# Attention and gated layer in float32 parts: the group loops of phase 2 written out on four engines

## The edit

Every group of phase 2 is written out, one after another, on TensorE, ScalarE, VectorE and the SyncE queue. The helper with the loop becomes a plain Python loop at build time, and so does TensorE's. The groups, their order, the waits and the buffers stay as they are; the counts that a wait compares with become constants. Phases 1 and 3 and GpSimd keep their loops.

```diff
-        def phase2_groups(eng, body, first, last):
-
-            t0, t1 = -(-first // RING3), last // RING3
-            for g in range(first, min(t0 * RING3, last)):
-                body(g // RING3, g % RING3, g)
-            with eng.Fori(t0, t1) as t:
-                for r in range(RING3):
-                    body(t, r, t * RING3 + r)
-            for g in range(t1 * RING3, last):
+        def phase2_groups(body, first, last):
+
+            for g in range(first, last):
                 body(g // RING3, g % RING3, g)
...
-            phase2_groups(sp, move_group, 1, NG - 2)
+            phase2_groups(move_group, 1, NG - 2)
...
-            for g in range(RING3):
-                group(0, g, g, g, 2)
-            whole = (NG - 2) // RING3
-            with pe.Fori(1, whole) as t:
-                for r in range(RING3):
-                    group(t, r, t * RING3 + r, 1, 2)
-            for g in range(whole * RING3, NG):
-                group(g // RING3, g % RING3, g, 1, NG - 1 - g)
+            for g in range(NG):
+                group(g // RING3, g % RING3, g, min(g, 1), NG - 1 - g)
...
-            phase2_groups(act, exponentials, 1, NG)
+            phase2_groups(exponentials, 1, NG)
...
-            phase2_groups(dve, maxima, 2, NG)
+            phase2_groups(maxima, 2, NG)
```

## The program it belongs to

```python
x = L0_attn_x                                   # (4, 1024, 256) float32
xn = _layernorm(x, axis=-1)
x = x + _L0_attn_ref(xn, Wq, Wk, Wv, Wo, bo) + _L0_ffn_ref(xn, lut, gate_idx, up_idx, down_idx)

def _L0_attn_ref(x, Wq, Wk, Wv, Wo, bo):        # 16 heads of 16 columns
    q, k, v = ((x @ W).reshape(b, s, H, DH) for W in (Wq, Wk, Wv))
    scores = jnp.einsum('bqhd,bkhd->bhqk', q, k)
    scores = jnp.where(causal, scores, -jnp.inf)
    attn = jax.nn.softmax(scores / np.sqrt(DH).astype(np.float32), axis=-1)
    return jnp.einsum('bhqk,bkhd->bqhd', attn, v).reshape(b, s, D_OUT) @ Wo + bo

def _L0_ffn_ref(x, lut, gate_idx, up_idx, down_idx):   # 256 -> 688 -> 256, 16 weight values
    gate, up = _ghost_linear(x, gate_idx, lut), _ghost_linear(x, up_idx, lut)
    return _ghost_linear(jax.nn.silu(gate) * up, down_idx, lut)
```

## The kernel as it stood

| what | value |
|---|---|
| time, median of 3 | 859.35 us (859.29 to 860.97) |
| the profiled execution, time | 860.0 us |
| its span, first to last instruction | 858.2 us |
| mean granted clock of TensorE | 0.941 |
| TensorE, matmul, busy | 754.2 us, 88% |
| VectorE busy | 535.8 us, 62% |
| GpSimd busy | 483.4 us, 56% |
| ScalarE busy | 432.9 us, 50% |

### Profiler output for the unedited kernel

How to read it: one execution, slowest core, us unless ns; L and a number is a source line. 1 busy time by engine, 2 the same in 40 slices (tenths; PEclk the granted TensorE clock), 3 DMA queues, 4 the chain that set the end, 5 groups by cost and what they waited for, 6 DMA issues and landing times.

```text
span 858.2 us, 19071 instructions
## 1 busy us (share of the span) xinstructions
PE 754.2 (88%) x6880; PEld 505.6 (59%) x6880; DVE 535.8 (62%) x646; ACT 432.9 (50%) x790; POOL 483.4 (56%) x180
## 2 busy tenths in 40 slices
PE   0899587989988997988789997998889999999998
PEld 0788454544445444444345454454448889988897
DVE  2576759777777773777657774787405545554443
ACT  1355120666676673676556764677763322333222
POOL 7111999999999999999999910000003223332130
PEclk9999675799999996899979997999999999999999
DMA  6699993663366244066244256160005443244400
GB/s 207 219 385 403 312 347 88 122 113 50 66 112 99 53 79 96 21 112 112 41 78 71 63 94 102 30 96 28 29 30 150 150 134 103 85 132 147 140 31 25
DMA packets 72035, 102.06 MB, mean 119 GB/s; under 512 B 24544, under 2 KB 47376, under 8 KB 71952
## 3 DMA queue, kind: packets, MB, share of 16 engines
q1 hardware_dynamic: 68784, 97.80, 45.2%
q10 hardware_dynamic: 3168, 3.15, 1.1%
HBM read 58.09 MB, written 42.21 MB: 117 GB/s over the span
## 4 chain that ended last, share of the span: by engine, by line
PE 72%; DVE 10%; ACT 7%; issue 5%; DMA 3%; POOL 2%; SPq 0%; ACTq 0%; DVEq 0%; POOLq 0%
PE ps L507 27%; PE ps L652 17%; PE ps L561 15%; DVE mx L925 7%; ACT ering L801 6%; PE ps L572 6%; PE ps L553 6%; DMA xin<-in_L_attn_x 2%; DVE xn L862 2%; POOL kst L1015 1%; DMA per_sum<-one_over_sums 1%; PE ps L516 1%; POOL rstd L1025 0%; PE ps L638 0%; DVE hid_lo L950 0%
## 5 line engine op out<-in xcount | busy, mean ns | idle before, releaser
L925 DVE TENSOR_REDUCE mx<-ps 128x2 f32<-128x1024 f32 (+2 forms) x320 | 349.1, 1115 | 128.9 <-PE ps L561 66.0
L801 ACT ACTIVATE ering<-ps 128x512 f32<-128x512 f32 x576 | 308.9, 601 | 195.7 <-PE ps L553 155.9
L561 PE MATMUL ps<-kst,qst 48*128 48x512 f32 (+3 forms) x768 | 249.5, 435 | 55.4 <-ACT ering L801 33.7
L572 PE MATMUL ps<-qst,kst 50*128 50x512 f32 (+3 forms) x768 | 233.9, 404 | 3.7 <-ACT ering L801 3.7
L561 PEld LDWEIGHTS ps<-kst,qst 48*128 48x128 f32 x768 | 119.8, 203 | 196.1 <-ACT ering L801 117.0
L1035 POOL TENSOR_SCALAR lut_tmp<-idx,lut_b 128x1408 f32<-128x1408 int32 (+1 forms) x45 | 232.7, 5171 | 4.6
L652 PE MATMUL ps<-ering,vg 128*32 128x512 f32 (+3 forms) x1536 | 167.5, 525 | 0.0
L1037 POOL TENSOR_TENSOR wf<-wf,lut_tmp 128x1408 f32<-128x1408 f32 (+1 forms) x45 | 147.6, 3279 | 3.8
L572 PEld LDWEIGHTS ps<-qst,kst 50*128 50x128 f32 x768 | 119.3, 197 | 15.1 <-ACT ering L801 13.3
L1053 POOL TENSOR_TENSOR cx<-cx,per_sum 128x1024 f32<-128x1024 f32 x8 | 19.7, 2468 | 125.9 <-DMA per_sum<-one_over_sums 125.9
L943 DVE TENSOR_TENSOR hid<-ps,gated 128x512 f32<-128x512 f32 x40 | 27.7, 692 | 94.8 <-ACT gated L819 94.8
(11 more groups left out here) (80 smaller groups left out, 959.1 us busy)
## 6 DMA issues: line engine op xcount, KB each, us to landing
qk_parts<-parts SPq DMA_DIRECT2D x32, 512.0 KB, 7.7
qst<-qk_parts SPq DMA_DIRECT2D x96, 128.0 KB, 4.4
kst<-qk_parts SPq DMA_DIRECT2D x96, 128.0 KB, 6.7
context<-ctx_sb SPq DMA_DIRECT2D x16, 512.0 KB, 6.3
xn_turned<-xth SPq DMA_DIRECT2D x8, 512.0 KB, 6.9
xn_turned<-xtl SPq DMA_DIRECT2D x8, 512.0 KB, 7.2
v_rows<-v_sb SPq DMA_DIRECT2D x8, 512.0 KB, 7.7
vg<-v_rows SPq DMA_DIRECT2D x32, 128.0 KB, 5.7
```

Of the source, the lines that this page charges most:

```text
L561: return nc.tensor.matmul(ps_m[i % MBANKS][:, p, o * w:(o + 1) * w], qst[r][rows, heads[o] // PAIR, qb * P:(qb + 1) * P], kst[r][rows, hea ...
L572: return nc.tensor.matmul(score_bank(r, slot_of(u))[:, col:col + w], kst[r][rows, h // PAIR, j * P:(j + 1) * P], qst[r][rows, h // PAIR, q ...
L801: nc.scalar.activation(ering[:, u % ERING], score_bank(r, slot_of(u)), ACT.Exp, scale=SCALE).then_inc(exp_done, 1)
L925: nc.vector.tensor_reduce(dst, ps_m[i % MBANKS][:, :, 0:n * w].rearrange("p e (h k) -> p e h k", k=w), AX.X, ALU.max).then_inc(reduced, 1)
```

## Measured

Change in run time: -2.6%.

| what | before | after |
|---|---|---|
| time, median of 4 | 860.16 us (859.29 to 862.74) | 838.88 us (834.21 to 841.15) |
| the profiled execution, time | 860.0 us | 834.21 us |
| its span | 858.2 us | 832.4 us |
| mean granted clock of TensorE | 0.941 | 0.965 |
| instructions in the span | 19071 | 17688 |

The ratio of the mean times is 0.9741, with a 95% interval of 0.9692 to 0.979: 21.3 us less by the medians, 25.8 us less between the two profiled executions.

What follows compares the result with a forecast made beforehand. The prediction took TensorE to bound phase 2 and its three loop boundaries to cost 26.6 us: 859.35 - 26.6 = 832.8, said as 833 us, with nothing added for fetching the longer program; range 827 to 843 us.

Steps and rivals of the forecast that it cites:

- what bounds phase 2: Phase 2, 234 to 324 us: TensorE is the bound, busy 80.90 of 90.00 us; a plain group lasts 29.23 us.
- the size of the sum: Phase 2, 281.65 to 600.58 us: ten groups take 318.93 us, ten plain ones 292.3, so three boundaries cost 26.6 us.
- the lower clock counts: Behind the first return, 17 us at granted clock 0.51: the stop costs twice, and this boundary costs 11.5 us.
- straight code does not stop: Groups written out in a row before TensorE's loop run without such a stop, so phase 2 written out should too.
- The strongest rival: Four engines' longer programs fetched with 2.47 us stops in twelve newly written-out groups: 29.6 us, about 862 us; slower 0.04.
- what the change removes are TensorE's loop boundaries: Phase 2: the cost removed is TensorE's two returns to its loop's start and its exit, 26.6 us together.
- slack on the others: Phase 2: ScalarE, VectorE and the SyncE queue lose their loops too but have slack; no gain was counted for them.
- the predicted time: Whole kernel: 833 us, with nothing added for fetching the longer program; range 827 to 843 us.

## Review

### Why the prediction was right, and the step of it that failed

**The main cause.** The time went because the returns to the start of phase 2's loops went, on TensorE and on ScalarE. Each return stopped its engine twice, for 2.1 to 3.6 us, and TensorE's clock fell behind it. With the loops of these two engines alone written out the kernel took 838.24 us, beside 838.14 for the whole change and 865.2 for the kernel before on that chip. A single return put back into the changed kernel, on TensorE, cost 10.7 us (846.18 against 835.46 us for the same loop with one pass and no return).

The Trainium skill, in "Runtime: NRT & Kernel Launch", section Instruction fetch mechanics, says that fetching runs ahead in sequence only, and that a taken branch to a target outside the part already held makes the engine wait for a fetch of it. The traces agree in what they can show: a return stops for 2.1 to 3.6 us twice, while an exit, behind which the instructions go on in a row, has no stop. The instruction packets of TensorE were 46 without a return, 49 with one and 53 with two; the packets of the queue that goes with ScalarE fell from 30 to 20 with its loop alone written out. TensorE's loop of the later phase, whose pass has about a third of the matmuls, returns three times as well. In the kernel before only three packets came on TensorE's queue from 640 to 858 us, and from 680 to 840 us TensorE was busy in all of each 40 us. That fits the condition which the Trainium skill puts on the target; how long a body may be was not tried.

**Right: what bounds phase 2.** TensorE was said to be the bound and a plain group to last 29.23 us. A plain group lasts 29.05 us in the changed kernel; nothing else moved up to take the place of the boundaries.

**Right: the size of the sum.** A boundary is the place where TensorE's loop returns or, the third, ends. Ten groups with all three took 318.93 us, and the boundaries were reckoned at 26.6 us from that. The same ten groups took 291.49 us afterwards, 27.4 us less. The sum was read from a stretch with the boundaries in it, so it held although the third was put down to the wrong engine, and the first two to one of two engines.

**Right: the lower clock counts.** A stop was said to cost twice, as idle time and as work at the lower level behind it. From 331 to 348 us TensorE ran 129 matmuls at 0.51 before and 194 at 1.00 afterwards. In the run with one return put back, 6.3 us of stops cost 8.8 to 10.7 us.

**Right: straight code does not stop.** The strongest rival priced a stop for fetching the longer program in each of twelve newly written-out groups, and 862 us. From 180 us to the end of phase 2 no stop over 0.5 us is left in the chain of waits of the changed kernel, and TensorE fetched 46 packets of instructions instead of 53.

**Wrong: "what the change removes are TensorE's loop boundaries", its two returns and its exit, with slack on the others.** TensorE's exit cost nothing: with a loop of one pass, which has an exit and no return, the kernel took 835.46 us, beside 838.14 for the changed kernel without it on another chip. The third boundary, near 521 us, was ScalarE's return: ScalarE stood 6.2 us in it and TensorE waited. With TensorE's loop alone written out the kernel took 852.67 us, not about 833, since ScalarE's three returns were left: the third as before, the first two no longer hidden behind TensorE's; with ScalarE's loop alone written out it took 855.51 us, 9.7 us less than the kernel before on that chip, where the prediction had nothing. ScalarE's busy share, 61.81 of 90 us, was read as slack. But TensorE waits for its exponentials all through a group (33.7 of the 55.4 us that TensorE stands idle before its score matmuls of L561 are put down to them), so a stop of 2.4 us on ScalarE had nothing to hide behind, unless TensorE stopped as well. Only VectorE and the SyncE queue had the slack claimed: putting their loops back made 0.1 us of difference. That the forecast time came true is luck in this respect: the change also wrote out ScalarE's loop, which the prediction priced at nothing, and with TensorE's loop alone the time was 852.67 us, outside the range.

**Too low: the predicted time.** It was 833 us and the median was 838.88, inside the range of 827 to 843. The profiled execution, at 834.21 us, is what the sum said. The others were 3.6 to 7 us longer, at mean clocks of 0.961 to 0.955 instead of 0.965. In a second profile, 4.7 us longer, TensorE works at the lower clock from 602 to 618 us, in the last group of phase 2, where the first has only part of 5 us of it. The prediction took one profile of the kernel before, which has no such stretch, as the rule. That the longer stretch explains the other executions too is argued from their clocks; they have no profiles. All six profiles of kernels with ScalarE's loop written out have such a stretch and the two with it kept have none, so part of it may be a price of the change itself; no run separates the two.

### What to carry to other kernels

A loop with a long body can cost at each return: here 5 to 11 us, in loops whose pass takes some 88 us and some thousand matmuls on TensorE. It need not: the loop of the later phase, with about a third of the matmuls in a pass, returned without a stop. Look in the chain of waits for pieces of issue of over 2 us at equal distances, count the instruction packets of the page, and see between which engine's instructions they stand. Write the loop out on every engine on which the bound engine waits within a fraction of a microsecond: if two of them return at the same place, doing one alone can show less than half of the gain (12.5 or 9.7 of 27.0 us here). When the stop and what follows are to be priced, take the distance between two equal events a boundary apart, less that of two without one; it holds the lower clock too.

### What the runs showed of the hardware

- A return to the start of a loop of phase 2 stopped the engine not once but twice: 2.47 and 2.41 us of issue, 2.38 and 2.11 us on TensorE in the kernel before; 2.74 and 3.57 us with one return put back; 2.26 and 3.18 us on ScalarE. Between the two stops TensorE began five matmuls in the kernel before, and ScalarE ran four exponentials with TensorE's loop alone written out. What the second stop waits for was not tried.
- Each return went with instruction packets fetched anew: 46 on TensorE's queue without a return, 49 with one, 53 with two.
- A loop with a shorter pass had neither. TensorE's loop of phase 3 (L734 of the kernel before) has four passes, and three returns; from 640 to 858 us TensorE ran 1304 matmuls, about 330 to a pass by estimate, against 1003 in 90 us of phase 2. Three packets were fetched on q8 in that time, and the chain of waits has no issue over 0.65 us. Busy time by stretch of the kernel before:

```profile
680.00:720.00 40.00, 40.00 (x264) 36.50 (x263) 22.34 (x26) 13.46 (x22) 15.38 (x10) 1.00 0.32 98
720.00:760.00 40.00, 40.00 (x229) 35.03 (x229) 17.91 (x27) 12.42 (x21) 7.47 (x5) 1.00 0.49 147
760.00:800.00 40.00, 40.00 (x266) 36.63 (x265) 21.19 (x26) 12.90 (x21) 15.40 (x10) 1.00 0.29 92
800.00:840.00 40.00, 40.00 (x227) 34.94 (x226) 18.41 (x27) 11.50 (x20) 7.42 (x5) 1.00 0.31 92
```

- An exit and an entry had no stop: clock 1.00 and 8.80 of 10.00 us busy around the exit of the loop put back.
- Two executions of one and the same program had a different granted clock late in phase 2: 0.66 over 5 us in one, 0.50 over 16 us in the other.
